# The turn of the router's gates moved from TensorE to VectorE, with the tokens of a tile taken in four stretches

## What was changed

The four transposes of TensorE and ScalarE's copy out of PSUM are left out. VectorE writes `gate_rows` itself, with one transpose that turns each 32x32 square of the 128x128 gates in its place, ahead of its multiplication of step 12. A square holds 32 tokens and all 32 rows of gates, so the gates of 32 partitions land on 32 partitions. For the rows to be whole in DRAM, the addition that writes `logit` gives its columns in another order (four stretches of 128 tokens, 32 from each make a tile), and the store takes 128 pieces of 128 numbers in place of 32 rows of 512. The first routed step on `misc_ps` bank 0 no longer waits for the copy.

```diff
--- before.py
+++ after.py
@@ -37,6 +37,7 @@
 TILES = N // 128
 TPB = BLK // 128
 BPT = 128 // SEQ
+QUADS = 128 // 32
 E = 8
 CH = 4
 NS = NB * CH
@@ -53,7 +54,7 @@
 WARM_BEFORE = 10
 WARM_BETWEEN = 1
 
-GATES_AFTER = 12
+GATES_AT = 12
 LOGITS_AFTER = {3: (0, 1), 4: (2,), 5: (3,)}
 TURN_AFTER = 6
 GATE_OPS = 22
@@ -138,7 +139,7 @@
         gate_a = sb("gate_a", [128, TILES, E])
         gate = sb("gate", [128, TPB, NB * E])
         logit = sb("logit", [2 * NB * E, BLK])
-        gate_rows = sb("gate_rows", [NB * E, BLK])
+        gate_rows = sb("gate_rows", [128, TPB * NB * E])
         gate_wide = sb("gate_wide", [128, GRING, BLK])
 
         activated = sb("activated", [C, ARING, BLK])
@@ -170,7 +171,6 @@
         score, is_best, pick_a, gate_b = by_expert(0), by_expert(128), by_expert(256), by_expert(128)
         best, rank = [chain_ps(384, TILES), chain_ps(400, TILES)], [chain_ps(416, TILES), chain_ps(432, TILES)]
         denom, denom_eps, by_score, by_half = (chain_ps(448 + TILES * i, TILES) for i in range(4))
-        gate_rows_ps = misc_ps[0:NB * E, 0, :]
 
 
         in_cond, in_mod_w, in_small = sem("in_cond"), sem("in_mod_w"), sem("in_small")
@@ -191,7 +191,7 @@
         logit_mm, logit_done, full_logit_done = sem("logit_mm"), sem("logit_done"), sem("full_logit_done")
         low_logit_done = sem("low_logit_done")
         logit_turned, score_done, router_chain = sem("logit_turned"), sem("score_done"), sem("router_chain")
-        gate_turned, gate_rows_done, gate_stored = sem("gate_turned"), sem("gate_rows_done"), sem("gate_stored")
+        gate_rows_done, gate_stored = sem("gate_rows_done"), sem("gate_stored")
         gate_wide_in = [sem(f"gate_wide_in{i}") for i in range(GRING)]
         pre_ready, mul_ready, act_done, hidden_done = sem("pre_ready"), sem("mul_ready"), sem("act_done"), sem("hidden_done")
         hi_done, lo_dve, lo_pool, down_done = sem("hi_done"), sem("lo_dve"), sem("lo_pool"), sem("down_done")
@@ -249,7 +249,7 @@
             sp.dma_start(up_w[:, SH:], w_up_routed).then_inc(in_up_r, 16)
             sp.dma_start(down_w[:, SD:], w_down_routed).then_inc(in_down_r, 16)
             sp.wait_ge(gate_rows_done, 1)
-            sp.dma_start(gate_dram, gate_rows[:]).then_inc(gate_stored, 16)
+            sp.dma_start(gate_dram.rearrange("r (q c) -> q r c", q=QUADS), gate_rows[:]).then_inc(gate_stored, 16)
             sp.wait_ge(gate_stored, 16)
             for m in range(NB * E):
                 if m >= GRING:
@@ -322,9 +322,6 @@
                         act.wait_ge(in_up_r, 16)
                         act.wait_ge(in_down_r, 16)
                     copy(upper[:, bass.ds(at, BLK)], full[:, bass.ds(at, BLK)]).then_inc(routed_hi, 1)
-                if n == GATES_AFTER:
-                    act.wait_ge(gate_turned, 1)
-                    copy(gate_rows[:], gate_rows_ps).then_inc(gate_rows_done, 1)
 
 
             def routed_high(m):
@@ -450,11 +447,16 @@
                 if n == TURN_AFTER:
                     dve.wait_ge(logit_mm, 1)
                     dve.wait_ge(cond_rows_done, 1)
-                    nc.vector.tensor_tensor(by_batch(logit[:]), by_batch(logit_rows_ps[0:2 * NB * E, :]),
-                                            batches(cond_rows, 0, BPB), ALU.add).then_inc(logit_done, 1)
+                    nc.vector.tensor_tensor(logit[:].rearrange("r (t q s) -> r q t s", q=QUADS, t=TPB),
+                                            logit_rows_ps[0:2 * NB * E, :].rearrange("r (q t s) -> r q t s", q=QUADS, t=TPB),
+                                            batches(cond_rows, 0, BPB).rearrange("r (q t) s -> r q t s", q=QUADS),
+                                            ALU.add).then_inc(logit_done, 1)
                 if n == TURN_AFTER + 1:
                     dve.wait_ge(score_done, 1)
                 gate_step(gates_first)
+                if n == GATES_AT:
+                    dve.wait_ge(router_chain, GATE_OPS)
+                    nc.vector.transpose(gate_rows[:], gate[:].rearrange("p t r -> p (t r)")).then_inc(gate_rows_done, 1)
                 dve.wait_ge(act_done, n + 1)
                 dve.wait_ge(mul_ready, n + 1)
                 mult(hidden[:, n % RING, :], activated[:, n % ARING, :], up_ps[:, 2 * (n % 2) + 1, :]).then_inc(hidden_done, 1)
@@ -696,13 +698,6 @@
                                                eye[0:2 * NB * E, 0:2 * NB * E])
                 last.then_inc(logit_turned, 1)
 
-            def turn_gates():
-
-                pe.wait_ge(router_chain, GATE_OPS)
-                for t in range(TPB):
-                    last = nc.tensor.transpose(gate_rows_ps[:, bass.ts(t, 128)], gate[:, t, :], eye)
-                last.then_inc(gate_turned, 1)
-
             for n in range(NS):
                 shared_up(n)
                 if 0 < n < NB - 1:
@@ -718,8 +713,6 @@
                     logits(b)
                 if n == TURN_AFTER:
                     turn_logits()
-                if n == GATES_AFTER:
-                    turn_gates()
 
             def lows_on_dve(m):
 
@@ -730,8 +723,6 @@
                 m = E * b + e
                 if m == 0:
                     pe.wait_ge(router_chain, GATE_OPS)
-                elif m == 1:
-                    pe.wait_ge(gate_rows_done, 1)
                 elif m < 6:
                     pe.wait_ge(hidden_done, NS - 1 if m < 4 else NS)
                 elif (m - 6) % E in POOL_EXPERTS:
```

## The program it belongs to

```python
s = jax.nn.sigmoid((router_in @ W_router.T).astype(jnp.float32))
_, topk_idx = jax.lax.top_k(s + router_bias, TOP_K)
s_sel = jnp.take_along_axis(s, topk_idx, axis=1)
denom = jnp.sum(s_sel, axis=1, keepdims=True)
gates = jnp.where(denom > 1e-09, s_sel / (denom + 1e-09), 1.0 / TOP_K).astype(x.dtype)
gates_full = jnp.sum(jax.nn.one_hot(topk_idx, N_EXPERTS, dtype=x.dtype) * gates[..., None], axis=1)
for e in range(N_EXPERTS):
    h = jax.nn.gelu(x_flat @ r_w1[e].T, approximate=False)
    routed_out = routed_out + h @ r_w2[e].T * gates_full[:, e:e + 1]
out = (shared_out + routed_out) / (N_SHARED + TOP_K)
```

## Where the time went without the edit

| | before |
|---|---|
| time, median of 3 runs (lowest to highest) | 94.98 us (94.93 to 96.72) |
| time of the profiled execution | 94.61 us |
| span of the profile | 92.7 us |
| PE (TensorE products) busy | 88.4 us, 95% of the span, 414 instructions |
| DVE (VectorE) busy | 72.5 us, 78% |
| ACT (ScalarE) busy | 67.3 us, 73% |
| POOL (GpSimd) busy | 43.8 us, 47% |
| chain that ended last, by engine | PE 94%, DVE 1%, issue 1% |
| gate store to DRAM, issue to landing | 1.6 us |

### Its profile

The page is one execution under the profiler, slowest core; times in us unless marked ns, Lnnn a source line. Parts: engine busy times, 40 slices in busy tenths (PEclk is TensorE's granted clock), DMA queues, the critical chain, the costliest instruction groups (busy, mean ns, idle before and its releaser), DMA issues.

```text
span 92.7 us, 1327 instructions
## 1 busy us (share of the span) xinstructions
PE 88.4 (95%) x414; PEld 72.1 (78%) x414; DVE 72.5 (78%) x129; ACT 67.3 (73%) x119; POOL 43.8 (47%) x48
## 2 busy tenths in 40 slices
PE   5979999999999999999999999999999999999980
PEld 5957668886888877888888888888888888888970
DVE  0678899999559999962899969799786987799740
ACT  4257979874996849559888778778778778779500
POOL 4166999832019999755050550504514334325500
PEclk9999999999999999999999999999999999999999
DMA  1899920000000000169977655555555567600203
GB/s 42 225 279 311 354 111 0 0 7 0 0 0 0 4 0 0 32 243 272 334 263 198 213 202 182 201 190 175 203 194 174 201 186 209 220 0 0 113 3 110
DMA packets 7525, 12.64 MB, mean 136 GB/s; under 512 B 960, under 2 KB 2240, under 8 KB 7520
## 3 DMA queue, kind: packets, MB, share of 16 engines
q1 hardware_dynamic: 7232, 12.37, 41.1%
q10 hardware_dynamic: 288, 0.20, 0.7%
HBM read 11.45 MB, written 1.11 MB: 136 GB/s over the span
## 4 chain that ended last, share of the span: by engine, by line
PE 94%; DVE 1%; issue 1%; ACT 0%; POOL 0%; DVEq 0%; POOLq 0%
PE up_ps L584 13%; PE up_ps L588 13%; PE up_ps L585 12%; PE acc_ps L588 10%; PE acc_ps L585 10%; PE acc_ps L584 10%; PE misc_ps L588 3%; PE misc_ps L584 3%; PE misc_ps L585 3%; PE acc_ps L596 3%; PE acc_ps L770 2%; PE acc_ps L767 2%; PE acc_ps L766 2%; PE misc_ps L591 2%; PE acc_ps L591 1%; PE misc_ps L684 1%
## 5 line engine op out<-in xcount | busy, mean ns | idle before, releaser
L514 POOL TENSOR_TENSOR hid_lo<-hidden,hid_hi 128x512 fp32r<-128x512 f32 x20 | 25.9, 1296 | 38.8 <-ACT hid_hi L272 38.8
L584 PE MATMUL up_ps<-x_hi,up_hi 128*128 128x512 f32 x50 | 20.7, 414 | 0.0
L588 PE MATMUL up_ps<-x_hi,up_lo 128*128 128x512 f32 x50 | 19.8, 396 | 0.0
L585 PE MATMUL up_ps<-x_lo,up_hi 128*128 128x512 f32 x50 | 19.6, 392 | 0.0
L272 ACT ACTIVATE hid_hi<-hidden 128x512 fp32r<-128x512 f32 x28 | 17.5, 625 | 2.6 <-DVE hidden L352 2.5
L588 PE MATMUL acc_ps<-hid_hi,down_lo 128*128 128x512 f32 x40 | 15.8, 394 | 0.0
L585 PE MATMUL acc_ps<-hid_lo,down_hi 128*128 128x512 f32 x40 | 15.7, 392 | 0.0
L339 ACT ACTIVATE up_ps<-up_ps 128x512 f32<-128x512 f32 x20 | 11.6, 582 | 5.5 <-PE up_ps L588 5.5
L584 PE MATMUL acc_ps<-hid_hi,down_hi 128*128 128x512 f32 x40 | 15.6, 390 | 0.0
L352 DVE TENSOR_TENSOR hidden<-activated,up_ps 128x512 f32<-128x512 f32 x16 | 10.9, 681 | 2.5 <-ACT activated L301 1.3
L301 ACT ACTIVATE activated<-up_ps 128x512 f32<-128x512 f32 x16 | 9.5, 592 | 4.5 <-PE up_ps L588 3.7
(11 more groups left out here) (113 smaller groups left out, 147.4 us busy)
## 6 DMA issues: line engine op xcount, KB each, us to landing
gate_wide<-gate_dram SPq DMA_DIRECT2D x32, 256.0 KB, 3.2
out_blocks<-xy SPq DMA_DIRECT2D x3, 256.0 KB, 3.3
x<-x_blocks SPq DMA_DIRECT2D x2, 256.0 KB, 4.4
up_w<-w_up_routed SPq DMA_DIRECT2D x1, 512.0 KB, 6.4
down_w<-w_down_routed SPq DMA_DIRECT2D x1, 512.0 KB, 7.2
x<-x_halves SPq DMA_DIRECT2D x2, 128.0 KB, 2.4
up_w<-w_up_pairs SPq DMA_DIRECT2D x2, 128.0 KB, 3.0
x<-x_halves SPq DMA_DIRECT2D x1, 256.0 KB, 3.3
```

What stands on the lines that cost most here:

```text
L514: return nc.gpsimd.tensor_tensor(out, full, upper, ALU.subtract)
L584: nc.tensor.matmul(out, w_hi, v_hi, start=first, stop=False)
L585: nc.tensor.matmul(out, w_hi, v_lo, start=False, stop=False)
L588: return nc.tensor.matmul(out, w_lo, v_hi, start=False, stop=last)
```

## Expected

The prediction took TensorE to bound the kernel where the change acts. From 94.98 us it took 0.44 for the four transposes and added 0.02 for the reordered addition, giving about 94.55 us, range 94.1 to 95.0.

## Timing with the edit

Change in run time: -0.51%.

The changed kernel takes 94.97 us (median of 22 runs), the kernel before 95.12 us in 22 runs of the same comparison. The ratio of the two is 0.9949, with a 95% interval of 0.9926 to 0.9973: 0.5% faster, clear of the noise, and far within 2%. Some executions of either kernel (6 of the 22 before, 9 of the 22 after) take 1.3 to 2 us more and are left out of every ratio here, which is why the medians lie closer together than the ratio says. On 95 us the ratio is worth 0.48 us (0.26 to 0.70).

What follows compares the result with a forecast made beforehand.

Steps and rivals of the forecast that it cites:

- The turn costs 0.44 us: TensorE's four transposes of the gates: without them the second product after starts at 35.93 instead of 36.37, saving 0.44 us.
- It is on the path: TensorE from the shared steps to the end: products follow each other at 0.23 us without a gap, the four transposes among them.
- ScalarE's copy is off the path: ScalarE's dropped copy, 0.57 us: falls where ScalarE has idle time soon after, so removing it gains nothing.
- VectorE's transpose takes about 0.29 us: Added VectorE operation on 128x128 numbers: 0.29 us, estimated from the last gate operation, up to 0.7 us if GpSimd slows it.
- It delays the multiplications of steps 12 and 13 by as much: VectorE after its added transpose: both multiplications start later by the transpose's time; TensorE wants the first about 2 us after its end.
- idle time by step 14 takes the delay up: VectorE sits idle for 0.49 us by step 14, so the delay is mostly absorbed and doesn't reach TensorE.
- The reordered addition costs 0.00 to 0.05 us: VectorE's addition of the logits, 0.67 us on the path just before their turn: same size and stretches, 0.0 to 0.05 us added.
- The way to 95.2 us by an addition at half the rate: Strongest way to the other side: the logits' addition runs at half rate, TensorE waits 0.67 us more, the kernel takes 95.2 us.
- The gates are first used some 5 us after the store: Store of the gates to DRAM: their first use comes some 5 us later, so it is not on the path.
- 94.98 - 0.44 + 0.02 = about 94.55 us: Whole kernel: earlier time 94.98, less 0.44 for the transposes, plus 0.02 for the reordered addition, gives about 94.55 us, -0.5%.

## Looking back

### Why the prediction was right

The main cause of the measured outcome: from step 12 on TensorE works without a pause up to the end and so sets the time, four transposes fewer give it 0.44 us, and all of it arrives at the end. The ratio of 0.9949 is worth 0.48 us of 95; the stretch from one product of step 12, which waits for VectorE in every version, to the last product went from 55.56 to 55.13 us. With the four transposes alone put back into the changed kernel the stretch was 55.57 us and the gain was gone (ratio to before 1.0035, 0.9993 to 1.0076), and with twelve of them in the kernel before it was 56.45 us (ratio 1.0099, 1.0059 to 1.0139).

- **The turn costs 0.44 us, since the products around it start 0.90 us apart where two plain steps take 0.46.** Right: they are 0.46 us apart after the change.
- **It is on the path, since from the shared steps to the end products follow each other at 0.23 us without a gap.** Right for the path, and the transposes put back and tripled show it: 0.44 and 0.89 us at the end for four and eight more. Without a gap holds from step 12 on only. Ahead of it TensorE waits a little for VectorE twice: the turn of the logits starts 0.35 us behind the product before it (0.40 after), and the product of step 12 named above is followed by the next 0.29 us later (0.30 after). Neither lies between the gates' turn and the end. TensorE is at full granted clock in all slices before and after, so the clock has no part in it.
- **ScalarE's copy is off the path.** Right: with a copy of the same size put back, and TensorE's wait for it, the stretch stayed at 55.13 us (ratio 0.9960, 0.9927 to 0.9993).
- **VectorE's transpose takes about 0.29 us, up to 0.7 if GpSimd slows it.** It took 0.30 us, with GpSimd busy from 35.28 to 36.58 us around it. The Trainium skill, "VectorE: DVE Perf Modes", section "The three transpose paths", gives 311 ns for 128x128 numbers of bf16, and says that VectorE turns squares of 32x32 only, each by itself; the trace agrees, with 305 ns for the same shape in fp32. That the squares are turned each by itself is why the change had to reorder the tokens.
- **It delays the multiplications of steps 12 and 13 by as much, and idle time by step 14 takes the delay up.** The result holds, TensorE saw nothing of it, but this step was wrong on the way. Counted from that product of step 12, the multiplication of step 12 started after 1.72 us against 1.62 before, a delay of 0.10 us and not 0.29, because in the kernel before VectorE had to wait there for ScalarE's activation. The multiplication of step 13 started after 3.89 us against 3.87, so that only 0.02 us were left: the subtraction between the two was held up by GpSimd anyway (1.67 us, where one takes 0.68 at 19.51 us with GpSimd idle). The 0.49 us of idle time at step 14 took up next to nothing; it went because TensorE reached that step 0.44 us sooner. With the transpose made four times the total was the same (ratio 0.9938, 0.9916 to 0.9960).
- **The reordered addition costs 0.00 to 0.05 us.** It was 0.00: 0.67 us before and after, with the turn 0.73 us behind its start in both. The way to 95.2 us by an addition at half the rate did not come about.
- **The gates are first used some 5 us after the store.** The prediction gave the store no price for its smaller pieces, and it has one. The lines of DMA issues (engine SP), before and after:

```profile
36.99 0.34 SPq L252 DMA_DIRECT2D gate_dram<-gate_rows  x1
38.64 38.10 SPq L257 DMA_DIRECT2D gate_wide<-gate_dram  x32
```

```profile
36.25 0.65 SPq L252 DMA_DIRECT2D gate_dram<-gate_rows  x1
39.14 37.34 SPq L257 DMA_DIRECT2D gate_wide<-gate_dram  x32
```

From the issue of the store to that of the first read behind it were 1.65 us with 32 rows of 512 numbers, and are 2.89 us with 128 pieces of 128 numbers (2.51 to 2.89 us in the four kernels that have them). The reads of the gates thus start 0.50 us later than before, although the rows were ready 0.7 us sooner. It cost nothing, since the first read lands 3.2 us later, at about 42.3 us, and VectorE first multiplies by gates at 44.05 us, when it is ScalarE that it has waited for. The margin went from 2.5 us (44.31 less 41.8) to 1.7 us.
- **94.98 - 0.44 + 0.02 = about 94.55 us, range 94.1 to 95.0.** The difference of 0.43 us came out (0.48 by the ratio, 0.43 by the trace). The time itself did so by luck in part: it was counted from a median of three runs, the medians of 22 runs were 95.12 and 94.97 us, and the latter lies only 0.03 us inside the upper bound.

### What to carry to other kernels

Where one engine runs without a pause to the end, a small job taken off it is worth its start-to-start time there, not its share of busy time, and what it costs on an engine that waits anyway is little or nothing; find both in the timeline before making the change. Work that moves brings its layout along: here the turn by squares needed another order of the tokens, which was free in an addition that was there already, and smaller pieces in a store, which were not free and were hidden only by a margin. To judge changes of half a microsecond, compare the stretch from a product that all versions have to the last product: it agreed within 0.01 us between versions where whole spans differed by up to 2 us from the first 15 us alone.

### What was unexpected of the hardware

VectorE's subtraction of step 11, with both operands in SBUF, ended 0.55 us after the GpSimd subtraction that was under way when it started, whether it started early or late in it. GpSimd's ended at 37.64 us in the kernel before, at 37.83 after and at 39.57 with VectorE's transpose made four times (start and duration added); VectorE's ended at 38.20, 38.39 and 40.12 us. That is 0.56, 0.56 and 0.55 us later, although VectorE's lasted 1.68, 1.67 and 1.09 us. The lines of VectorE and GpSimd in the kernel before, and that of GpSimd after:

```profile
36.52 1.68 DVE L355 TENSOR_TENSOR hid_lo<-hidden,hid_hi 128x512 fp32r<-128x512 f32 x1
36.35 1.29 POOL L514 TENSOR_TENSOR down_lo<-down_w,down_hi 128x512 fp32r<-128x512 f32 x1
```

```profile
36.55 1.28 POOL L516 TENSOR_TENSOR down_lo<-down_w,down_hi 128x512 fp32r<-128x512 f32 x1
```

The same subtraction takes 0.68 us at 19.51 us in the kernel after, where GpSimd is idle until 20.33. So up to the end of the other's instruction VectorE seems to do little or nothing, and a delay ahead of such a wait was free here. The Trainium skill, "SBUF — State Buffer", section "SBUF: two separate sides", says that VectorE and GpSimd share a pair of ports under an exclusive lock for a whole instruction, that a VectorE operation with two SBUF inputs needs it against a GpSimd operation that reads SBUF, and that whichever starts second blocks fully; the trace agrees, as 0.55 of the 0.68 us of work lie behind the end of GpSimd's. The transpose, with one operand, showed no such stretch under GpSimd's subtractions: 0.30 us, in all four kernels that have it.

The beginning of a run varies by far more than the change is worth. The marks of the six profiled executions lie at 34.25, 34.42, 34.56, 35.22, 36.16 and 36.21 us, and behind them the versions with the same transposes on TensorE agree within 0.01 us. What makes the beginning vary was not tested.
